# Second-layer shared experts on 512 tokens at a time with their weights stationary, and four moves of work around them

**Trace summary.** The page is one execution under the profiler, slowest core; times in us unless marked ns, Lnnn a source line. Parts: engine busy times, 40 slices in busy tenths (PEclk is TensorE's granted clock), DMA queues, the critical chain, the costliest instruction groups (busy, mean ns, idle before and its releaser), DMA issues.

```text
span 466.4 us, 8276 instructions
## 1 busy us (share of the span) xinstructions
PE 356.5 (76%) x2359; PEld 203.0 (44%) x2359; DVE 280.5 (60%) x791; ACT 201.7 (43%) x467; POOL 164.5 (35%) x220
## 2 busy tenths in 40 slices
PE   0003397789999999999983665667766899998996
PEld 0002184435555545555442444444554345444664
DVE  3999859645555555555558639395877155554365
ACT  1301245255555555555413737355731355554221
POOL 2060204756666666666310000002310533300560
PEclk9999998999999999999995558596985699999999
DMA  8999970094222322345557930000002223321232
GB/s 236 353 302 271 341 192 0 23 298 128 91 91 91 91 92 92 92 106 172 164 183 296 272 107 3 0 1 0 4 3 88 69 91 92 94 68 45 80 114 79
DMA packets 28780, 57.32 MB, mean 123 GB/s; under 512 B 3825, under 2 KB 13937, under 8 KB 28737
## 3 DMA queue, kind: packets, MB, share of 16 engines
q1 hardware_dynamic: 20785, 38.38, 27.0%
q0 software_dynamic: 6336, 17.31, 12.7%
q10 hardware_dynamic: 1616, 1.11, 0.8%
HBM read 44.72 MB, written 12.06 MB: 122 GB/s over the span
## 4 chain that ended last, share of the span: by engine, by line
PE 66%; DVE 18%; issue 8%; ACT 3%; POOL 2%; DMA 2%; DVEq 0%; ACTq 0%; SPq 0%; POOLq 0%
PE bank L1226 19%; PE bank L1253 13%; PE bank L1100 5%; PE bank L1237 5%; PE bank L1302 4%; PE bank L1217 3%; PE bank L1111 3%; PE bank L1314 3%; PE bank L1151 2%; PE bank L1089 2%; DMA x_sb<-x 2%; DVE x_sb L947 1%; DVE att_nm L979 1%; PE bank L1333 1%; DVE st L704 1%
## 5 line engine op out<-in xcount | busy, mean ns | idle before, releaser
L1226 PE MATMUL bank<-arena,xT 128*64 x272 | 112.5, 496 | 1.3 <-ACT xT L608 1.3
L1229 PE MATMUL bank<-xn,xT 128*64 128x384 f32 (+1 forms) x272 | 112.5, 497 | 0.0
L482 POOL DMA_INDIRECT xg<-m_xn,tab x68 | 65.7, 967 | 61.3 <-PE bank L1217 52.5
L1253 PE MATMUL bank<-arena,hT 96*64 (+1 forms) x272 | 70.4, 381 | 1.9 <-DVE hT L906 1.3
L1256 PE MATMUL bank<-xn,hT 96*64 96x256 f32 (+1 forms) x272 | 70.4, 381 | 0.0
L601 ACT ACTIVATE xn<-arena 128x768 f32 (+1 forms) x68 | 56.3, 827 | 21.9 <-issue 21.8
L931 DVE TENSOR_TENSOR hh<-sg,bank 128x192 f32<-128x192 f32 (+1 forms) x71 | 24.8, 350 | 63.0 <-ACT sg L624 63.0
L474 POOL DMA_INDIRECT m_ys<-ysb,dest x48 | 47.4, 988 | 23.9 <-issue 12.8
L1253 PEld LDWEIGHTS bank<-arena,hT 96*64 96x64 f32 (+1 forms) x272 | 34.8, 135 | 38.7 <-issue 28.2
L608 ACT ACTIVATE xT<-bank 128x256 f32<-128x256 f32 x71 | 27.2, 383 | 47.8 <-PE bank L1217 47.1
L1302 PE MATMUL bank<-arena,xn 32*128 32x256 f32 x128 | 23.0, 521 | 27.7 <-issue 21.4
(11 more groups left out here) (173 smaller groups left out, 615.2 us busy)
## 6 DMA issues: line engine op xcount, KB each, us to landing
arena<-w_gu SPq DMA_DIRECT2D x3, 3456.0 KB, 18.8
arena<-w_dn SPq DMA_DIRECT2D x3, 1728.0 KB, 24.5
arena<-m_ys SPq DMA_DIRECT2D x8, 512.0 KB, 5.5
m_ys<-ysb SPq DMA_DIRECT2D x20, 128.0 KB, 1.7
arena<-w_gu SPq DMA_DIRECT2D x2, 1056.0 KB
m_xn<-xn SPq DMA_DIRECT2D x2, 1024.0 KB, 6.4
arena<-w_gu SPq DMA_DIRECT2D x1, 1408.0 KB
arena<-w_gu SPq DMA_DIRECT2D x1, 1152.0 KB, 11.5
```

The source lines that it names most:

```text
L482: nc.gpsimd.indirect_dma_start(out=xg[:, b, :], out_offset=None, in_=xn_d[L.name], in_offset=bass.IndirectOffsetOnAxis(ap=d["tab"][:, s:s ...
L1226: T.matmul(bank[2 + s % 2][0:BLOCK, 0:2 * J2], xT[:, s % 2, c, 0:BLOCK], arena[:, bass.ds(off + c * 2 * J2, 2 * J2)], start=(c == 0), stop ...
L1229: return T.matmul(bank[2 + s % 2][BLOCK:P, 0:2 * J2], xT[:, s % 2, c, BLOCK:P], gu2[:, s % 2, cols], start=(c == 0), stop=(c == C - 1), ti ...
L1253: T.matmul(bank[6 + s % 2][0:BLOCK, 0:H], hT[0:L.J, s % 2, a, 0:BLOCK], arena[0:L.J, bass.ds(off + L.gu + a * H, H)], start=(a == 0), stop ...
```

**Timings so far.**

| what | before |
|---|---|
| time, median of 3 runs | 466.25 us |
| the profiled execution: its own time, its span | 468.48 us, 466.4 us |
| busy share of the span: TensorE, VectorE, ScalarE, GpSimd | 76%, 60%, 43%, 35% |
| 244 to 335 us, attention: TensorE, VectorE, ScalarE busy; granted TensorE clock | 55.74, 60.40, 50.53 of 91.00 us; 0.68 |
| 380 to 400 us, expert tiles of the second layer: TensorE, GpSimd busy; granted clock | 20.00, 6.61 us; 1.00 |
| 430 to 440 us, shared experts of the second layer: TensorE busy; granted clock | 10.00 us; 1.00 |
| one step of those (gate and up, down, two turns), 456.34 to 458.72 us in the chain | 2.38 us |
| an addition of two 128 x 1024 arrays on VectorE (line 772) | 1.24 us |

**Computes.**

```python
# x: 4 x 256 x 256 (1024 tokens of 256 numbers); ctx: 4 x 256 x 256; all float32
x = x + L0_xattn(layernorm(x), ctx)     # an fp8-like rounding of both, in blocks of 128, then x @ ctx^T
x = x + L0_ffn(layernorm(x))            # 32 experts of width 192, top 4, one shared expert of width 192
x = x + L1_xattn(layernorm(x), ctx)     # 8 heads of 32 channels: softmax(q k^T * scale) v, times gamma
x = x + L1_ffn(layernorm(x))            # 8 experts of width 176, top 2, a shared one of width 352

def L0_ffn(x):
    top_vals, top_idx = top_k(x @ router_w.T + router_b, 4)
    rw = softmax(top_vals) * 1.8
    return sum_k rw[k] * ((silu(x @ gate[e_k].T) * (x @ up[e_k].T)) @ down[e_k].T) \
           + (silu(x @ shared_gate.T) * (x @ shared_up.T)) @ shared_down.T

def L1_ffn(x):
    topk_p, topk_i = top_k(softmax(x @ gate_w.T), 2)
    return sum_k topk_p[k] * ((silu(x @ w1[e_k].T) * (x @ w2[e_k].T)) @ w3[e_k].T) \
           + (silu(x @ sw1.T) * (x @ sw2.T)) @ sw3.T
```

**Change tried.** Five things change. (1) In the first attention, ScalarE scales the normalised tokens in 16 blocks where VectorE did it in two operations, and VectorE does the two operations that round the context weights where GpSimd did them. (2) In the first layer's routing, GpSimd's additions of the early shared results move behind its first gathers. (3) In the second attention the queries of tiles 0 and 1 are made ready together; the reciprocal deviations for the later pairs go to GpSimd, asked for some heads ahead; and the rows of tiles 2 to 7 are taken in before head 8. (4) The second layer scatters its rows home as the first does and reads them back in order. (5) The second layer's shared expert, as one of 352 numbers, is worked in 6 units, three chunks (128, 128, 96 numbers) for each half of the tokens: the weights are the stationary operand, 512 tokens move, and the product comes out already turned for down. One unit is done within the routing, five after the expert tiles. Parts of the diff:

```diff
@@ -211,6 +210,20 @@
+        WIDE = L1.S * 2 * L1.J
+        held_units = [(half, q) for half in range(2) for q in range(-(-WIDE // P))]
+        held_dn = C * 2 * WIDE
@@ -287,13 +297,18 @@
-        every = {L.name: [(i, t) for i in range(L.S) for t in range(NT)] for L in (L0, L1)}
-        n_early = {"m0": 4, "m1": 1}
-        n_mid = {"m0": 1, "m1": 1}
+        every = {"m0": [(i, t) for i in range(L0.S) for t in range(NT)], "m1": []}
+        n_early = {"m0": 4, "m1": 0}
+        assert max(n_early.values()) <= BUFS
...
+        def held_banks(n):
+            return (4, 5) if n == 0 else (2 * (1 - n % 2), 2 * (1 - n % 2) + 1)
@@ -315,8 +330,10 @@
-        by_pair = {4: (2, 3), 12: (4, 5), 19: (6, 7)}
-        by_pool = {22: (0, 1), 24: (2, 3), 28: (4, 5)}
...
         @block.sync
@@ -348,9 +365,6 @@
-                        sp.dma_start(ys_d[L.name][s * P:(s + 1) * P, :],
-                                     ysb[:, s % BUFS, :]).then_inc(m["y_stored"][s % BUFS], 16)
                     if L.tiles - BUFS < s + 1 <= L.tiles - BUFS + len(last_work[L.name]):
@@ -364,6 +378,14 @@
+            def rows_of_tokens(L):
+                for t in range(NT):
+                    if t >= 4:
+                        sp.wait_ge(*returned(L, t - 4))
+                    at = (t * P + 1) * L.K
+                    sp.dma_start(back_rows[L.name][:, t], ys_d[L.name][at:at + P * L.K, :].rearrange(
+                        "(p k) h -> p k h", k=L.K)).then_inc(returned(L, t)[0], 16)
@@ -380,22 +402,35 @@
-            cuts = [(L1.S + L1.E) * i // 3 for i in range(4)]
-            for i in range(3):
+                sp.wait_ge(*returned(L0, t))
+            J2 = 2 * L1.J
+            for c in range(C):
+                for up in range(2):
+                    at, of = c * 2 * WIDE + up * WIDE, (2 * c + up) * J2
+                    sp.dma_start(arena[:, at:at + WIDE].rearrange("p (e j) -> p e j", j=J2),
+                                 w_gu1[:, 0:L1.S, of:of + J2]).then_inc(w1_in, 16)
+            for e in range(L1.S):
+                for h in range(2):
+                    j = e * J2 + h * L1.J
...
+                        of = j - e * J2 - h * L1.J
+                        sp.dma_start(arena[r:r + n, held_dn + q * H:held_dn + (q + 1) * H],
+                                     w_dn1[of:of + n, e, h * H:(h + 1) * H]).then_inc(w1_in, 16)
+                        j += n
+            cuts = [L1.S + L1.E * i // 2 for i in range(3)]
+            for i in range(2):
                 experts(L1, cuts[i], cuts[i + 1], w_gu1, w_dn1, w1_in)
...
             store_tiles(L1)
+            rows_of_tokens(L1)
@@ -433,10 +468,6 @@
-            pool.wait_ge(c_mag, 1)
-            link(nc.gpsimd.tensor_tensor(v_c, v_c, c_c, ALU.add))
-            nc.gpsimd.tensor_tensor(wq.rearrange("p b k n -> p (b k n)"), v_c, c_c, ALU.subtract).then_inc(wq_ready, 1)
@@ -448,18 +479,17 @@
-                                                ALU.add).then_inc(q["added"], 1)
+                for n in range(len(work)):
+                    pool.wait_ge(q["evacuated"], n + 1)
+                    if n >= 2:
+                        pool.wait_ge(q["ht_done"], n - 1)
+                    nc.gpsimd.tensor_tensor(hh[:, n % 2, 0:2 * L.J], sg[:, n % 2, 0:2 * L.J], up[:, n % 2, 0:2 * L.J],
+                                            ALU.mult).then_inc(q["h_ready"], 1)
+            def early_add(L, n):
+                q, t = M[L.name]["early"], early_work[L.name][n][1]
+                pool.wait_ge(q["y_copied"], n + 1)
+                nc.gpsimd.tensor_tensor(x_sb[:, t, :], x_sb[:, t, :], ysb[:, n, :], ALU.add).then_inc(q["added"], 1)
@@ -479,43 +509,32 @@
+                        if s - BUFS < n_early[L.name]:
+                            early_add(L, s - BUFS)
...
-                    if L is L0 and s == ahead - 1:
-                        pool.wait_ge(dest_ready, 1)
-                    if L is L0 and s >= ahead:
+                    if s == ahead - 1:
+                        pool.wait_ge(dest_ready, m["nth"])
+                    if s >= ahead:
                         home(s - ahead)
-                for s in range(L.tiles - ahead, L.tiles if L is L0 else 0):
+                for s in range(L.tiles - ahead, L.tiles):
...
-            def gather_back(L):
-                m, d = M[L.name], small[L.name]
-                for b in range(BUFS):
...
-                        nc.gpsimd.indirect_dma_start(
-                            out=back_rows[L.name][:, t, k, :], out_offset=None, in_=ys_d[L.name],
-                            in_offset=bass.IndirectOffsetOnAxis(ap=d["back"][:, t, k:k + 1], axis=0)
-                        ).then_inc(landed, 16)
...
             def deviations(i):
+                _, tiles, asked, _ = chains[i]
+                a, b = tiles[0], tiles[-1] + 1
                 pool.wait_ge(stats_ready, i + 2)
-                inverse_deviation(nc.gpsimd, link, by_pool[sorted(by_pool)[i]], 1.0)
-                pool.sem_inc(rstd_ready, 1)
+                inverse_deviation(nc.gpsimd, link, tiles, SCALE if asked else 1.0)
+                link(nc.gpsimd.tensor_tensor(nmr[:, a:b], mv[:, a:b, 0], rstd[:, a:b], ALU.mult))
+                nc.gpsimd.tensor_scalar(nmr[:, a:b], nmr[:, a:b], -1.0, None, ALU.mult).then_inc(rstd_ready, 1)
             early_shared(L0)
             gathers(L0)
-            for i in range(len(by_pool)):
+            for i in range(len(chains)):
                 deviations(i)
-            early_shared(L1)
             gathers(L1)
-            gather_back(L1)
@@ -533,6 +552,11 @@
+            act.wait_ge(rin_ready, 1)
+            for a in range(16):
+                block_of = v_x[:, a * P:(a + 1) * P]
+                nc.scalar.activation(block_of, block_of, ACT.Copy, scale=rin_x[:, a:a + 1]).then_inc(xs_ready, 1)
@@ -654,35 +676,40 @@
-            queries(1, [0])
-            softmax_exp(0)
-            softmax_exp(1)
-            queries(2, [1])
-            softmax_exp(2)
+            act.wait_ge(chain_ready, 1)
+            for t in range(2):
+                normalise(t, q_ready)
...
-                if g in by_pair:
-                    queries(3 + sorted(by_pair).index(g), by_pair[g])
+                for i, (_, tiles_of, asked, turn) in enumerate(chains):
+                    if asked and turn == g:
+                        act.wait_ge(rstd_ready, i + 1)
+                        for t in tiles_of:
+                            normalise(t, q_ready)
...
+            def held_gate(n):
+                act.wait_ge(held_g, n + 1)
+                if n >= 2:
+                    act.wait_ge(held_m, n - 1)
+                r = held_rows(n)
+                nc.scalar.activation(held_sg[0:r, n % 2, :], bank[held_banks(n)[0]][0:r, :], ACT.Silu).then_inc(held_s, 1)
+            held_gate(0)
+            act.wait_ge(w1_in, w1_all)
+            tiles(L1)
+            for n in range(1, len(held_units)):
+                held_gate(n)
@@ -748,29 +775,30 @@
-            link(V.scalar_tensor_tensor(out=amx[:], in0=amx[:], scalar=ACT_EPS, in1=amx[:], op0=ALU.max, op1=ALU.max))
+            link(V.tensor_scalar(amx[:], amx[:], ACT_EPS, None, ALU.max))
             link(V.reciprocal(rin_x[:], amx[:]))
-            link(V.scalar_tensor_tensor(out=rin_x[:], in0=rin_x[:], scalar=FP8_MAX, in1=rin_x[:], op0=ALU.mult, op1=ALU.max))
-            n = NT * H // 2
-            for i in range(2):
-                v16 = v_x[:, i * n:(i + 1) * n].rearrange("p (a n) -> p a n", n=P)
-                V.tensor_tensor(v16, v16, rin_x[:, 8 * i:8 * i + 8].unsqueeze(2).broadcast_to([P, 8, P]), ALU.mult)
+            V.tensor_scalar(rin_x[:], rin_x[:], FP8_MAX, None, ALU.mult).then_inc(rin_ready, 1)
+            link(V.tensor_tensor(v_c, v_c, c_c, ALU.add))
             for t in range(NT):
...
+            n = NT * H // 2
             for i in range(2):
                 v, c = v_x[:, i * n:(i + 1) * n], c_x[:, i * n:(i + 1) * n]
+                dve.wait_ge(xs_ready, 8 * (i + 1))
                 link(power_of_two(c, v))
                 link(V.tensor_tensor(v, v, c, ALU.add))
                 V.tensor_tensor(qx[:, i * n:(i + 1) * n], v, c, ALU.subtract).then_inc(xq_ready, 1)
+                if i == 0:
+                    V.tensor_tensor(wq.rearrange("p b k n -> p (b k n)"), v_c, c_c, ALU.subtract).then_inc(wq_ready, 1)
@@ -858,17 +884,17 @@
-                if L is L0:
-                    dve.wait_ge(kth_done, 1)
...
+                dve.wait_ge(kth_done, m["nth"])
+                more = kth[:, 0:L.tiles]
+                link(V.scalar_tensor_tensor(out=more, in0=bank[0][:, 0:L.tiles], scalar=0.0, in1=spare[:, 0:L.tiles],
+                                            op0=ALU.is_equal, op1=ALU.mult))
+                for k in range(1, K):
+                    link(V.scalar_tensor_tensor(out=more, in0=bank[3][:, 256 + (k - 1) * L.tiles:256 + k * L.tiles],
+                                                scalar=float(k), in1=more, op0=ALU.mult, op1=ALU.add))
```

(201 more changed lines are left out.)

43 lines of the change are left out of this document (6 added, 37 removed).

**Outcome.** Faster: a run takes 5.8% less time than it did.

The changed kernel took 440.07 us (median of 4 runs, 438.96 to 440.37) against 466.5 us beside it: a ratio of 0.9424, 95% interval 0.9388 to 0.9459. The forecast of 440 us holds. The profiled execution took 440.37 us with a span of 438.6 us, 27.8 us under the 466.4 of before; the profiled execution of before (468.48 us) was 2.0 us slower than its median, so the traces show 1.4 us more of a difference than the medians.

The account below looks back on a forecast made before the run. TensorE was taken to bound both expert stages, VectorE the first attention, and hand-overs to hold up the second. The sum 466.25 - 4 - 1 - 14 - 7.4 gave about 440 us, 8 times in 10 between 430 and 451.

Parts of the forecast that it names:

- The first attention: First attention: two small VectorE operations fall to some 0.5 us, scaling hides on ScalarE, two operations added; net 4 us less.
- The second attention: Second attention: TensorE's stalls go with deviations asked for ahead on GpSimd and rows taken in early; 14 us less.
- the three stalls (20.3 us): Second attention: TensorE waits 7.69, 7.04 and 5.58 us while VectorE takes rows in and works out the next queries' deviations.
- The cost named: Second attention: two rows-in ahead of the first maxima cost 4 to 5 us back.
- The tail: Second layer's shared experts: 33.3 us of old steps become 25.9 us of products; 7.4 us less.
- The new side: Shared experts after the change: ten pairs of gate-up products at 1.73 us and ten of down at 0.86, together 25.9.
- The old side: Shared experts before the change: 14 steps of 2.38 us each, turns included, 33.3 us.
- the scatter costs nothing in the tiles: Second layer's expert tiles: scattering adds about 1 us of GpSimd per tile, hidden in tiles of 2.8 us.
- The moved additions: First layer's routing: moving the additions out of it gives perhaps 1 us more.

**Why the prediction held, and where its steps were off.**

The kernel went from 466.5 to 440.07 us, as forecast (440). The main causes are two, each run by itself: the second attention, in which the rows are taken in early and VectorE no longer works out the deviations for the next queries while TensorE waits (13.5 us less alone), and the second layer, whose shared experts run as six units of 512 tokens under rows that come home scattered (12.6 us less alone).

- The first attention was forecast to give 4 us and gave 4.4. Before, VectorE's two small operations took 2.40 and 4.26 us, ending at 26.72 and 31.29, just behind GpSimd's two long ones (22.18 to 26.68 and 26.76 to 31.26); with GpSimd's gone they take 0.18 and 0.17. The Trainium skill, page "SBUF — State Buffer", section "SBUF: two separate sides", says that VectorE's instructions with two inputs in SBUF and GpSimd's share a port pair under an exclusive lock, and that the loser waits out the whole instruction; the trace agrees: both small operations of before read two such inputs, and the reciprocal between them, with one, took 0.25 us. The change also gave the two a form with one such input, and no run separates this from the removal of GpSimd's work. No run moved this part alone either: the two parts that ran alone leave some 1 us of the measured time for it and the moved additions together, within their noise, while in the traces the first expert tile begins at 88.23 to 91.59 us in five executions with the new first attention and at 93.81 to 95.32 in three with the old.
- The second attention was forecast at 14 us less and gave 13.5. The reason given, that the three stalls (20.3 us) lie in VectorE's order and go away when the rows are taken in early and the deviations are asked for ahead on GpSimd, holds: they are gone. The cost named, 4 to 5 us for taking rows in ahead of the first maxima, is there too: the two waits at the start of the stretch grew by 4.6 us together. Of the 13.5 us, 9.9 are less idle time of TensorE and 3.6 less busy time, at a granted clock of 0.79 against 0.71. With the same order and the deviations on VectorE the kernel took 447.85 us, 5.0 above by ratio, as twelve small operations, 2.3 us, stand ahead of the maximum and the reciprocal that the rest waits for; with them on VectorE at the head where the queries are needed it took 450.78, another 4.3. So the engine and asking ahead count about the same by these times, and the early rows with what is left some 4 us. After the prediction I took the order for nearly all of it, and that was wrong.
- The tail was forecast at 7.4 us less and gave 10.2. The new side was right: 25.9 us of products forecast, 26.0 measured (409.8 to 435.8). The old side was mis-sized: I multiplied 14 steps of 2.38 us to 33.3, but the old stretch ran 35.3 us (427.45 to 462.74), since its first step took 2.65 us and its last one 4.02 (458.72 to 462.74), with a turn, a copy and a product of its own that no further step lay over; and behind its last product stood an addition and two row additions (1.5 us) where the new one has four additions mostly under TensorE's last products (0.5 us past them).
- That the scatter costs nothing in the tiles held: they took 58.7 us, and 58.1 with the units kept and the results stored as they lie. I did not say that the tail's gain needs the scatter. With the units kept and the rows gathered by index the kernel took 448.32 us, and its tail 37.4 us against 28.8 with the scatter and 38.95 before. Sixteen gathers, two in flight, took 26.6 us, and 27.9 in the kernel before; the old stretch of 35.3 us hid them, the new one of 26 does not. The scattered rows need only eight reads in order, all landed 12.2 us after the last tile. So with the rows gathered the fewer and longer products give 1.6 us in the tail, and with the rows scattered home 10.2. No run has the scatter with the old steps.
- The moved additions were forecast at 1 us less, and this step missed: the additions put back changed nothing that can be told (0.9411 against 0.9424), and in the profiled execution the stretch from the first attention to the first tile grew by 1.4 us. From the counts' products to the first tile, four traces with the additions moved took 21.86 to 24.74 us and four with them in place 22.78 to 24.45. The spread goes with how many of the shared products took 2.3 to 2.8 us where the others took some 1.5, and why they did is open.

The sum came out because misses cancel: the tail gave 2.8 us more than forecast and the second layer's routing and tiles 1.7 that I had not counted (its first tile's products took 0.51 us against 0.84), while from the first attention to the second 2.0 us were lost where 1 had been counted as gained; and 1.4 of the 27.8 us in the traces come from the profiled execution of before, which took 2.0 us more than the median where that of the changed kernel took 0.3 more. The short first products go with the unit of 512 tokens in the routing: all six traces with it have 0.51 us, both without it 0.84. The granted clock in the routing does not explain them: with the second attention's change alone it was 0.65 as in the changed kernel, against 0.50 before, and the products took 0.84.

**What to carry to other kernels.**

A wait of TensorE that ends on VectorE is cured by what stands in VectorE's order ahead of the operation waited for: ask for a chain of tiny operations on an idle engine some steps ahead, and count its length (here 2.3 us) as delay of everything behind it. When a stage that hides a transfer is made shorter, time the transfer against the new length before counting the gain. A stretch of equal steps is worth its steps plus its fill and its end; read it from first start to last end.

**What the runs showed of the hardware that was not expected.**

GpSimd's indirect gathers of 128 rows of 1 KB from memory, at most two in flight, each landed 2.7 to 3.2 us after issue (up to 4.4 in the kernel before), so that 16 took 26.6 us; two contiguous rows of each of 128 tokens (256 KB) by SyncE's queue took 2.6 to 4.2 us, 3.7 in the median. The same code took 21.86 and 24.74 us from the counts' products to the first tile in two executions, both at a granted clock of 1.00 over the stretch: the shared products of 384 columns took 1.46 us in the one, and 2.76 and 2.77 for the first two in the other.
